# Layer 1 attention: on five heads ScalarE copies the projected values in front of the exponential instead of behind it

## What was changed

Within head t ScalarE now takes those units of `MIDST[t]` that lie in `ps_s` before the exponential of head t+2, and the other units after it, as before. This concerns one values unit on each of the heads 3, 5, 7, 9 and 13. No instruction is added or removed, and the order on the other engines stays as it is.

```diff
@@ -1065,10 +1065,14 @@
                 copy_turned(L1, t)
                 for i in QUANT[t - 2] if t >= 2 else []:
                     square_weights(i)
+                for unit in MIDST[t]:
+                    if unit in IN_PS_S:
+                        take(unit)
                 if t + 2 < HEADS:
                     exponentials(L1, t + 2)
                 for unit in MIDST[t]:
-                    take(unit)
+                    if unit not in IN_PS_S:
+                        take(unit)
```

## What the kernel has to compute

```python
q = _split_heads(queries @ Wq.T, N_HEAD, D_KEY)        # 16 heads of 64
k = _split_heads(keys @ Wk.T, N_HEAD, D_KEY)
v = _split_heads(values @ Wv.T, N_HEAD, D_VALUE)
scores = jnp.einsum('bhqd,bhkd->bhqk', q, k) * D_MODEL ** (-0.5) + attn_bias
weights = jax.nn.softmax(scores, axis=-1)
out = jnp.einsum('bhqk,bhkd->bhqd', weights, v)
return out.transpose(0, 2, 1, 3).reshape(B, Sq, H * Dv) @ Wp.T
```

## The kernel as it stood

| what | value |
|---|---|
| time, median of 3 runs | 189.78 us |
| profiled execution, its own time | 189.72 us |
| its span, from first to last instruction | 187.9 us |
| spans of the 8 cores | 186.1 to 187.9 us |
| granted TensorE clock, mean of each core | 0.998 to 1.000 |
| TensorE matmul busy | 176.5 us (94%) |
| VectorE busy | 140.6 us (75%) |
| ScalarE busy | 118.2 us (63%) |
| GpSimd busy | 57.7 us (31%) |
| chain that ended last | TensorE 65%, VectorE 20%, issue 5%, DMA 5%, ScalarE 3% |

### Profiler output for the unedited kernel

One profiled execution on the slowest core, in us unless ns is written; L12 is line 12 of the kernel. 1 busy time (PEld: TensorE's weight loads), 2 busy tenths in 40 slices (PEclk: granted clock), 3 DMA queues, 4 the chain that ended last, 5 costly groups with the idle time before them and its releaser, 6 DMA issues.

```text
span 187.9 us, 4482 instructions; the slowest of 8 cores (186.1 to 187.9 us)
## 1 busy us (share of the span) xinstructions
PE 176.5 (94%) x1786; PEld 147.5 (78%) x1786; DVE 140.6 (75%) x321; ACT 118.2 (63%) x208; POOL 57.7 (31%) x68
## 2 busy tenths in 40 slices
PE   7989999999989999999999999999999998988793
PEld 7657789777767789888897888978889897785682
DVE  2336798988897897883849888575848997595992
ACT  4254589998965146379456586575855786486430
POOL 8029200008435910000002635528133383300000
PEclk9999999999999999999999999999999999999999
DMA  2953869999369500000000000000004100000000
GB/s 60 196 210 79 201 178 232 235 330 303 131 195 246 232 3 0 0 3 0 2 0 3 0 0 5 0 0 3 2 0 157 70 2 3 0 3 0 0 3 28
DMA packets 4452, 14.65 MB, mean 78 GB/s; under 512 B 848, under 2 KB 1360, under 8 KB 3536
## 3 DMA queue, kind: packets, MB, share of 16 engines
q1 hardware_dynamic: 4288, 14.30, 26.7%
q10 hardware_dynamic: 144, 0.07, 0.1%
HBM read 11.09 MB, written 0.13 MB: 60 GB/s over the span
## 4 chain that ended last, share of the span: by engine, by line
PE 65%; DVE 20%; issue 5%; DMA 5%; ACT 3%; SPq 1%; DVEq 0%; ACTq 0%
PE ps_t L557 10%; PE ps_o L669 9%; PE ps_j L540 7%; PE ps_s L618 6%; DMA t_ctxT<-ctxT_dram 5%; DVE t_probs L1154 3%; PE ps_s L600 3%; PE ps_s L551 3%; PE ps_t L551 3%; PE ps_s L540 3%; PE ps_s L725 2%; PE ps_t L835 2%; PE ps_o L540 2%; PE ps_o L529 2%; PE ps_j L529 2%
## 5 line engine op out<-in xcount | busy, mean ns | idle before, releaser
L918 ACT ACTIVATE t_probs<-t_probs,t_negmax 128x1024 f32<-128x1024 f32 x32 | 36.8, 1150 | 17.9 <-DVE t_negmax L1154 17.8
L930 ACT ACTIVATE t_pt<-ps_t 128x512 f32<-128x512 f32 x49 | 27.4, 599 | 5.2 <-PE ps_t L557 5.0
L557 PE MATMUL ps_t<-t_ident,t_probs 128*128 128x128 f32 x224 | 30.0, 274 | 0.4 <-DVE t_pt L1174 0.4
L557 PEld LDWEIGHTS ps_t<-t_ident,t_probs 128*128 128x128 f32 x224 | 25.6, 140 | 4.6 <-issue 1.0
L456 POOL TENSOR_SCALAR t_rec_wide<-t_rec 128x128 f32<-128x128 f32 x12 | 4.7, 388 | 58.6 <-DVE t_rec L1161 26.6
L669 PE MATMUL ps_o<-t_pt,t_v 128*64 128x128 f32 (+1 forms) x416 | 21.5, 277 | 1.0 <-ACT t_v L1025 0.6
L1154 DVE CUSTOM_DVE_ANT_0 t_probs<-ps_s,t_mask_bias 128x1024 f32<-128x1024 f32 x16 | 19.4, 1219 | 3.3 <-PE ps_s L600 3.2
L669 PEld LDWEIGHTS ps_o<-t_pt,t_v 128*64 128x64 f32 (+1 forms) x416 | 16.7, 124 | 5.6 <-issue 4.2
L1154 DVE CUSTOM_DVE_ANT_0 t_probs<-ps_s,t_fside 128x1024 f32<-128x1024 f32 x16 | 19.4, 1216 | 2.0 <-PE ps_s L618 2.0
L483 POOL TENSOR_TENSOR t_w_fp<-t_w_fp,t_wblk 128x512 bf16<-128x512 bf16 x12 | 12.7, 1059 | 25.6 <-DVE t_w_fp L1396 25.6
L750 PE MATMUL ps_t<-t_clock 128*128 128x128 bf16 x218 | 14.9, 236 | 2.8 <-POOL t_clock L407 1.0
(11 more groups left out here) (270 smaller groups left out, 435.5 us busy)
## 6 DMA issues: line engine op xcount, KB each, us to landing
t_w_raw<-w_ff_dram SPq DMA_DIRECT2D x3, 1024.0 KB, 12.3
t_k<-t_k_hi SPq DMA_DIRECT2D x16, 128.0 KB, 3.5
t_ctxT<-ctxT_dram SPq DMA_DIRECT2D x2, 512.0 KB, 9.0
t_k<-t_k_lo SPq DMA_DIRECT2D x8, 128.0 KB, 3.9
t_wk<-wk_dram SPq DMA_DIRECT2D x1, 1024.0 KB, 8.6
t_wq<-wq_dram SPq DMA_DIRECT2D x1, 1024.0 KB, 8.4
t_wv<-wv_dram SPq DMA_DIRECT2D x1, 1024.0 KB, 12.2
t_wp<-wp_dram SPq DMA_DIRECT2D x1, 1024.0 KB, 5.6
```

What stands on the lines that cost most here:

```text
L557: mm = pe.transpose(bank[:, i * P:(i + 1) * P], piece, eye)
L918: act.activation(probs[:, t % NB, :], probs[:, t % NB, :], ACT.Exp, scale=-1.0, bias=negmax[:, n, t:t + 1], accum_out=den[:, n, t:t + 1]). ...
L930: act.activation(pt[:, g % 2, t % L.side, chunks, :].rearrange("p c q -> p (c q)"), turn_bank(L, t, half)[0], ACT.Copy).then_inc(s["copyac ...
```

## Timing with the edit

Faster: a run takes 1.2% less time than it did.

| | before | after |
|---|---|---|
| time, median | 189.78 us | 187.56 us |
| ratio of the times, 95% interval | | 0.9877 (0.9852 to 0.9902) |
| profiled execution, its own time | 189.72 us | 187.56 us |
| its span | 187.9 us | 185.7 us |
| spans of the 8 cores | 186.1 to 187.9 us | 183.7 to 185.7 us |

The ratio is 1.23% off, which on 189.78 us is 2.3 us (1.9 to 2.8 us). Both medians are of 5 executions; one execution of the changed kernel, in which the cores of one die were granted a lower clock, counts in its median and not in the ratio.

The account below looks back on a forecast made before the run. The prediction took TensorE to bound the kernel where the change acts. Removing four holes (1.3 us) and head 13's wait (0.6 us) takes off 1.9 us: 189.78 - 1.9 = 187.9 us, between 187.4 and 188.8 us.

Parts of the forecast that it names:

- TensorE bounds the kernel here, with hardly a hole: Where the change acts, the chain that ended last was to run through TensorE's matmuls from head to head almost without gaps.
- the holes are the wait for this copy: TensorE's gaps before the next pair's scores, 0.31 us on head 5, were read as waiting for the values copy's bank.
- The copy fits into idle time, and the exponential starts no later: On head 5 the copy was to run from about 110.15 to 110.73 us, with the exponential still starting at 110.87 us.
- VectorE has 0.4 to 0.6 us to spare on most of these heads and follows TensorE otherwise: Before taking the scores, VectorE was to have more slack than the 0.3 us by which they come earlier.
- Some hundredths may be left as new waits: On VectorE or GpSimd, new waits of some hundredths of a us might remain after the change.
- The sum, 1.3 + 0.6 = 1.9 us, and the tail moves up whole: 1.9 us was to leave TensorE's path and all work behind it to move up, from 189.78 to 187.9 us.
- the hole: Four gaps on TensorE before scores, assigned to heads 3, 5, 7 and 9, were to save 1.3 us in all.
- the wait for the last values: On head 13 the weighing of the last values waits for the copy; removing this was to save 0.6 us.
- The way to no gain, that the values come later than the maximum: Five exponentials each start up to 0.57 us later; a fifth of 2.9 us reaching the end gives 190.4 us; slower: 0.02.

## Looking back

### Why the prediction was right, and where its sum was short

The main cause, shown: ScalarE signalled the copy of the projected values late, because the copy stood behind an exponential that had to wait for a row maximum. The scores of the next pair of heads need the PSUM bank that this copy frees, and behind head 13 the weighing (the matmuls that apply the probabilities to the values, L669) needs the values themselves. Moving the copy in front took four holes of 0.31 to 0.38 us and one of 0.64 us out of TensorE's sequence, which was on the path that sets the end. Two runs settle it. With the copy in front and an unneeded copy of the same size put in its old place, the kernel kept the gain (ratio to the kernel before 0.9889, interval 0.9863 to 0.9915). With the signal moved from the copy to that unneeded one, and the work on ScalarE left the same, it took as long as before (1.0008, 0.9992 to 1.0024).

Point by point:

- **TensorE bounds the kernel here, with hardly a hole, and the holes are the wait for this copy.** Right up to head 10, and right about the holes. On heads 11 to 14 the step missed: there the chain that ended last ran from 140.97 us through VectorE's work, the last exponential and the copy (its last piece ends at 155.93 us), and TensorE, busy beside it, waited 0.64 us at the end. Moving the copy cut that path, as the copy no longer stands behind the last row maximum. The two paths are close: the changed kernel's chain still goes through VectorE from 140.12 to 144.14 us. The profile called the four holes "issue" and named no releaser. That the scores started 0.10 us after the copy's end (112.02 + 0.57 = 112.59, then 112.69 us) was the clue, and with the signal moved to the unneeded copy the same distance of 0.10 us showed again. TensorE's weight load for these scores started at 112.66 us, 0.07 us after the copy's end, so 0.03 us of the 0.10 lie between that load and the matmul. In the Trainium skill, "Perfetto Trace Analysis", section "DVE / Act Engine Instruction (TENSOR_ADD, Activation, etc)", the semaphore update of a ScalarE instruction is pushed where its profiled window ends and then still has to reach the other engines; the 0.07 us leave room for that, though no run here shows what they consist of.
- **The copy fits into idle time, and the exponential starts no later.** Right, barely. The prediction had the copy end 0.14 us before the exponential; on head 5 it ended 0.11 us before it, and 0.07 us before the row maximum. It fits because TensorE has the values ready before VectorE has the maximum. The Trainium skill, "PSUM — Partial Sum Buffer", section "Engine vs sequencer instructions", calls ScalarE's queue a strict FIFO. That agrees with the trace of before, where a copy whose values were ready at 110.12 us ran only at 112.02 us, behind the exponential.
- **VectorE has 0.4 to 0.6 us to spare on most of these heads and follows TensorE otherwise.** The first half is right, for heads 6, 8 and 10. On head 6 it was ready at 113.50 us and took the scores at 113.64 us, so 0.14 us of its 0.48 us were left; on heads 8 and 10 it waited 0.70 us for them, before 0.58 and 0.59 us. The second half missed. On head 4 VectorE was busy when the scores were ready and took them at 103.28 us, 0.84 us late (before at 103.06 us, 0.24 us late), while TensorE shows no wait there; and from head 11 on the path ran through VectorE, as said above.
- **Some hundredths may be left as new waits.** At most 0.02 us: between 92 and 160 us the profile lists no wait of TensorE's matmuls, and the one short gap behind a row maximum, in front of the scores on head 12, went from 0.10 to 0.12 us.
- **The sum, 1.3 + 0.6 = 1.9 us, and the tail moves up whole.** The mechanism was right and its size too small; the term that was mis-sized is the hole, at 1.3 us for what came to 1.58 us, and likewise the wait for the last values, at 0.6 us for what came to 0.71 us. The idle time in front of a matmul is not all that a stall costs. In the chain, which counts a piece from the end of the one in front, the scores behind a hole took 1.65 to 1.67 us and without it 1.59, and the weighing behind the wait for the last values 1.97 us and without it 1.90. From the start of the turns (the transposes of the probabilities, L557) to the start of the weighing, the four pairs took 2.92, 2.83, 2.84 and 2.86 us before and 2.47, 2.46, 2.47 and 2.47 us after, 1.58 us in all. From the turns of head 14 to the end of the weighing behind them, which takes the last values, it was 4.94 us before (153.09 to 158.03) and 4.23 after (151.57 to 155.80), 0.71 us. That makes 2.29 us. The whole stretch from the keys' projection behind head 2 to the start of the last VectorE instruction went from 90.50 us to 88.20 us, so 2.30 us: the account closes, and the tail did move up whole. The measured 2.3 us (1.9 to 2.8 us) agrees with it; by the times alone 1.9 us could not be told from 2.3.
- **The way to no gain, that the values come later than the maximum.** It did not happen on any of the five heads: ScalarE had the values and was done with the copy before the maximum each time. Behind the copy it still idled 0.33 us for the maximum on head 13 and 0.18 us on head 3; on heads 5, 7 and 9 the copy ended 0.07 to 0.08 us before the maximum.

The two parts act separately, and their gains add up within the intervals. With the copy moved on heads 3, 5, 7 and 9 alone the kernel was 0.86% faster (0.59 to 1.13%), and a wait of 0.66 us for the values stayed; moved on head 13 alone it was 0.27% faster (0.11 to 0.43%), and the four holes stayed.

### What to carry to other kernels

Where an engine works through its instructions in order, an instruction that others wait for should not stand behind one that is itself still waiting: compare when the inputs of the two are ready, and put the one that is ready first in front if it ends before the other could have started. A small hole that the profile calls "issue" in front of the engine that bounds the kernel is worth a look at every semaphore of that instruction; one whose producer ends the same short time before every such hole (here 0.09 to 0.10 us before each of the four) is the first suspect, and giving the same signal late with the work unchanged proves or clears it. Count for such a hole somewhat more than its idle time. And read the whole chain, not its largest share: here it left TensorE for VectorE on the last heads, so a further saving on TensorE alone may find VectorE in the way there; no run here tried one.

### What the runs showed of the hardware

Each of the five stalls of TensorE cost 0.06 to 0.08 us more than the idle time that the profile shows in front of the matmul. Two timelines of the scores show the start of it, first behind a hole (the kernel in which the unneeded copy gives the signal), then without one (the same work with the signal at the copy of the values):

```profile
110.77 1.03 PE L558 MATMUL ps_t<-t_ident,t_probs 128*128 128x128 f32 x8
112.15 0.50 PE L619 MATMUL ps_s<-t_k_hi,t_q_hi 64*128 64x512 f32 x2 [0.35 <-issue]
112.45 0.43 PE L619 MATMUL ps_s<-t_k_lo,t_q_hi 64*128 64x512 f32 x2
```

```profile
110.81 1.03 PE L558 MATMUL ps_t<-t_ident,t_probs 128*128 128x128 f32 x8
111.77 0.50 PE L619 MATMUL ps_s<-t_k_hi,t_q_hi 64*128 64x512 f32 x2
112.11 0.39 PE L619 MATMUL ps_s<-t_k_lo,t_q_hi 64*128 64x512 f32 x2
```

Without the hole the first scores begin at 111.77 us, 0.07 us before the turns in front of them end (110.81 + 1.03 = 111.84): the records of successive matmuls overlap here. The idle time of a hole is counted from the end of the turns, so it leaves these 0.07 us out. That the stall costs just this overlap is a reading and not shown: the second pair of scores matmuls starts 0.30 us behind the first after the hole and 0.34 us without it, so part is won back, and up to the weighing the loss is again 0.06 us. The ends of matmuls are modelled in this profile, but the starts in the timeline give the same sum: from the first turn to the first matmul of the weighing it was 3.01, 2.92, 2.93 and 2.95 us before on the four pairs and 2.56, 2.55, 2.56 and 2.56 us after, again 1.58 us in all.
